# Down product of a mixture-of-experts layer in three f16 halves instead of f32, with the normalised tokens written by ScalarE

**Trace summary.** The page is one execution under the profiler, slowest core; times in us unless marked ns, Lnnn a source line. Parts: engine busy times, 40 slices in busy tenths (PEclk is TensorE's granted clock), DMA queues, the critical chain, the costliest instruction groups (busy, mean ns, idle before and its releaser), DMA issues.

```text
span 718.3 us, 17139 instructions
## 1 busy us (share of the span) xinstructions
PE 615.7 (86%) x5484; PEld 506.7 (71%) x5484; DVE 538.0 (75%) x1789; ACT 326.5 (45%) x821; POOL 441.9 (62%) x465
## 2 busy tenths in 40 slices
PE   2669558755067999999999999999999999999996
PEld 1321436644035888888898888888888888888873
DVE  8999987873645778877777777887777777788563
ACT  1582234433002444555555554455455555444563
POOL 6450088787577777776767666666666766676000
PEclk9765688997566999999999999999999999999999
DMA  9800011110133333333333333333333333333000
GB/s 259 268 1 0 3 45 42 51 42 29 28 103 104 105 113 113 112 111 96 111 103 103 88 103 96 103 96 103 103 96 103 103 99 92 92 108 104 9 9 12
DMA packets 45981, 62.15 MB, mean 87 GB/s; under 512 B 19939, under 2 KB 34872, under 8 KB 45944
## 3 DMA queue, kind: packets, MB, share of 16 engines
q0 software_dynamic: 18352, 46.26, 21.9%
q1 hardware_dynamic: 25778, 15.22, 7.5%
q10 hardware_dynamic: 1814, 0.20, 0.2%
HBM read 53.77 MB, written 7.89 MB: 86 GB/s over the span
## 4 chain that ended last, share of the span: by engine, by line
PE 69%; POOL 14%; DVE 8%; issue 5%; DMA 2%; ACT 1%; POOLq 0%; SPq 0%
PE py L1287 25%; PE ph L1278 18%; PE pagg L1213 15%; POOL rec_scratch L557 11%; DVE posf L749 3%; PE pagg L1225 3%; PE pmisc L1267 2%; POOL stage L582 2%; PE pmisc L1125 1%; PE pmisc L1258 1%; PE pagg L1233 1%; DMA stage<-h_scratch,gidx 1%; PE ptr L1251 1%; ACT wide L1096 1%; DVE w1p L722 1%
## 5 line engine op out<-in xcount | busy, mean ns | idle before, releaser
L582 POOL DMA_INDIRECT stage<-h_scratch,gidx x342 | 333.4, 975 | 142.4 <-issue 96.9
L1096 ACT ACTIVATE wide<-ph,b1T,fac 128x128 f32<-128x128 f32 (+1 forms) x400 | 157.9, 452 | 225.7 <-PE ph L1278 216.5
L1287 PE MATMUL py<-w2s,wide 128*128 128x256 f32 (+1 forms) x800 | 211.2, 387 | 3.5 <-ACT wide L1096 3.5
L1278 PEld LDWEIGHTS ph<-wide,w1p 128*128 128x128 f16 x2400 | 148.5, 98 | 30.2 <-ACT wide L1096 1.6
L1278 PE MATMUL ph<-wide,w1p 128*128 128x128 f16 (+1 forms) x2400 | 164.4, 218 | 0.0
L1213 PE MATMUL pagg<-stage 128*128 128x256 f16 x1026 | 152.4, 281 | 10.5 <-DMA stage<-h_scratch,gidx 9.7
L950 DVE SCALAR_TENSOR_TENSOR wide<-py,sm,wide 128x256 f32<-128x256 f32 (+1 forms) x200 | 96.0, 480 | 76.6 <-PE py L1287 75.1
L1287 PEld LDWEIGHTS py<-w2s,wide 128*128 128x128 f32 (+1 forms) x800 | 134.2, 188 | 20.2 <-ACT wide L1096 4.2
L1213 PEld LDWEIGHTS pagg<-stage 128*128 128x128 f16 x1026 | 106.8, 115 | 20.4 <-issue 11.7
L557 POOL DMA_INDIRECT rec_scratch<-cellrow,placeof x56 | 79.3, 1416 | 61.5 <-ACT cellrow L1027 44.8
L864 DVE TENSOR_TENSOR stage<-stage,recd 128x512 f16<-128x512 f16 x250 | 98.6, 420 | 2.4
(11 more groups left out here) (233 smaller groups left out, 709.9 us busy)
## 6 DMA issues: line engine op xcount, KB each, us to landing
stage<-h_scratch,gidx POOLq DMA_INDIRECT x342
xt<-in_x SPq DMA_DIRECT2D x1, 3072.0 KB
h_scratch<-hs SPq DMA_DIRECT2D x24, 128.0 KB, 1.7
out<-wide SPq DMA_DIRECT2D x24, 128.0 KB
w1s<-in_L_ffn_w SPq DMA_DIRECT2D x1, 2048.0 KB, 12.1
w2s<-in_L_ffn_w SPq DMA_DIRECT2D x1, 2048.0 KB, 11.5
rec_scratch<-w1p POOLq DMA_DIRECT2D x1, 929.0 KB, 9.1
rec_scratch<-cellrow,placeof POOLq DMA_INDIRECT x56
```

The costliest lines, as they stand in the source:

```text
L582: pool.indirect_dma_start(G[:, c, :, :].rearrange("p s d -> p (s d)"), None, h_dram[:, :], bass.IndirectOffsetOnAxis(ap=gidx[:, q, c:c + 1 ...
L1096: ins = a.activation(hT[:, e % 2, m, 0:tokens(b)], ph[e % 2][:, m * P:m * P + tokens(b)], ACT.Gelu, bias=b1T[:, e * KC + m:e * KC + m + 1] ...
L1278: ins = t.matmul(ph[e % 2][:, m * P:m * P + tokens(b)], lhsT=w1p[:, w, e, c, m * P:(m + 1) * P], rhs=x2p[:, q, r, c, 0:tokens(b)], start=( ...
L1287: ins = t.matmul(py[e % 2][0:tokens(b), 0:D], lhsT=hT[:, e % 2, m, 0:tokens(b)], rhs=w2s[:, e * KC + m, :], start=(m == 0), stop=(m == KC ...
```

**Timings so far.**

| what | value |
|---|---|
| time, median of three runs | 723.91 us |
| time of the profiled execution | 720.11 us |
| its span | 718.3 us |
| PE busy | 615.7 us (86%) |
| DVE busy | 538.0 us (75%) |
| ACT busy | 326.5 us (45%) |
| POOL busy | 441.9 us (62%) |
| mean granted clock of TensorE | 0.917 |

**Computes.**

```python
# x [3125, 256], 50000 edges (src sorted by draw, dst skewed to low numbers)
h = layernorm(x) @ weight                                # [3125, 256]
x = x + segment_sum(edge_weight[:, None] * h[dst], src, 3125) + b
t = layernorm(x)                                         # tokens
logits = t @ router_w.T                                  # 8 experts
rw, re = top_k(softmax(logits), 2);  rw = rw / sum(rw)
combine = zeros(N, 8).at[arange(N)[:, None], re].set(rw)
out = t
for e in range(8):
    hid = gelu(t @ w1[e] + b1[e], approximate=False)     # [3125, 256]
    out = out + combine[:, e:e+1] * (hid @ w2[e] + b2[e])
x = x + out
```

**Change tried.** The down weights `w2` and the experts' bias `b2` are scaled by powers of two and split into high and low f16 halves ahead of the pipeline; their bounds come from sums that ScalarE accumulates. In the pipeline ScalarE also writes the high half of each hidden activation (`hp[..., 0]`) and VectorE the low half, and the down product becomes three f16 products. The combining weights are split in the same way and the bias becomes two f16 products over 128 rows. The up product and its gelu run three experts ahead instead of two, and `hp` has four buffers. The normalised tokens are written by ScalarE with a scale and a shift, and VectorE only computes the shift. TensorE transposes the tokens ahead of the sums of that slot instead of behind them.

```diff
+        w2p = w1s[:, :, :].rearrange("p a n -> p (a n)").bitcast(f16).rearrange("p (s e c n) -> p s e c n", s=2, e=NE, c=KC)
...
+        hp = xt[:, 0:HB, :].rearrange("p a d -> p (a d)").bitcast(f16).rearrange("p (a s c n) -> p a s c n", a=HB, s=2, c=KC)
...
+            dve.wait_ge(s_b2hi, 1)
+            v.scalar_tensor_tensor(b2p[E0:E0 + NE, 1, :], b2s[E0:E0 + NE, :], fac[E0:E0 + NE, 7:8], b2p[E0:E0 + NE, 0, :], ALU.mult, ALU.subtract).then_inc(s_b2lo, 1)
+            dve.wait_ge(s_hi2, 1)
+            for e in range(NE):
+                v.tensor_tensor(w2p[:, 1, e, :, :], w2s[:, e * KC:(e + 1) * KC, :], w2p[:, 0, e, :, :], ALU.subtract).then_inc(s_split2, 1)
...
-                v.tensor_scalar(x2[:, q, :], x1[:, q, :], mv[:, q, 0:1], rstd[:, q, :], ALU.subtract, ALU.mult)\
-                 .then_inc(s_x2, 1)
+                v.scalar_tensor_tensor(shift[:, q, :], mv[:, q, 0:1], -1.0, rstd[:, q, :], ALU.mult, ALU.mult).then_inc(s_shift, 1)
...
+            def low_weights(b, q):
+
+                dve.wait_ge(s_cTc, b + 1)
+                v.scalar_tensor_tensor(combT[E1:E1 + NE, q, :], ptr[E1:E1 + NE, 256:256 + P], fac[E1:E1 + NE, 9:10], combT[E1:E1 + NE, q, :], ALU.mult, ALU.subtract)\
+                 .then_inc(s_cTlo, 1)
+
+            def low_hidden(b, e):
+
+                n = tokens(b)
+                dve.wait_ge(s_hhi, NE * b + e + 1)
+                v.scalar_tensor_tensor(hp[:, e % HB, 1, :, 0:n], hT[:, e % 2, :, 0:n], fac[:, 5:6], hp[:, e % HB, 0, :, 0:n],
+                                       ALU.mult, ALU.subtract).then_inc(s_hl, 1)
...
+                    if exp and e + 2 < NE:
+                        low_hidden(b - 2, e + 2)
+                    if mid and e + 2 >= NE:
+                        low_hidden(b - 1, e + 2 - NE)
                     if exp:
                         add_expert(b - 2, q, e)
+                    if exp and e == 1:
+                        low_weights(b - 2, q)
...
+            def norm_tokens(b, q):
+                act.wait_ge(s_shift, b + 1)
+                a.activation(x2[:, q, :], x1[:, q, :], ACT.Identity, bias=shift[:, q, :], scale=rstd[:, q, :]).then_inc(s_x2, 1)
...
             def hidden(b, e):
 
+                n = tokens(b)
                 act.wait_ge(s_h1, NE * b + e + 1)
-                wait(act, s_y, NE * b + e - 1)
+                wait(act, s_hl, NE * b + e - 1)
                 for m in range(KC):
-                    ins = a.activation(hT[:, e % 2, m, 0:tokens(b)], ph[e % 2][:, m * P:m * P + tokens(b)], ACT.Gelu,
+                    ins = a.activation(hT[:, e % 2, m, 0:n], ph[e % 2][:, m * P:m * P + n], ACT.Gelu,
                                        bias=b1T[:, e * KC + m:e * KC + m + 1], scale=fac[:, 3:4])
                 ins.then_inc(s_gelu, 1)
+                act.wait_ge(s_gelu, NE * b + e + 1)
+                wait(act, s_y, NE * b + e - HB + 1)
+                a.mul(hp[:, e % HB, 0, :, 0:n], hT[:, e % 2, :, 0:n], fac[:, 5:6]).then_inc(s_hhi, 1)
...
-                    if exp and e + 2 < NE:
-                        hidden(b - 2, e + 2)
+                    if exp and e + LA < NE:
+                        hidden(b - 2, e + LA)
...
             def bias(b, q):
-                pe.wait_ge(s_cTc, b + 1)
-                t.matmul(pmisc[:, 256:512], lhsT=combT[:, q, :], rhs=b2s[:, :], start=True, stop=True).then_inc(s_yb, 1)
+                pe.wait_ge(s_cTlo, b + 1)
+                t.matmul(pmisc[:, 256:512], lhsT=combT[:, q, :], rhs=b2p[:, 0, :], start=True, stop=False)
+                t.matmul(pmisc[:, 256:512], lhsT=combT[:, q, :], rhs=b2p[:, 1, :], start=False, stop=True).then_inc(s_yb, 1)
...
             def down(b, q, e):
-                pe.wait_ge(s_gelu, NE * b + e + 1)
+                pe.wait_ge(s_hl, NE * b + e + 1)
...
+                n = 0
                 for m in range(KC):
-                    ins = t.matmul(py[e % 2][0:tokens(b), 0:D], lhsT=hT[:, e % 2, m, 0:tokens(b)], rhs=w2s[:, e * KC + m, :],
-                                   start=(m == 0), stop=(m == KC - 1))
+                    for w, r in PARTS:
+                        n += 1
+                        ins = t.matmul(py[e % 2][0:tokens(b), 0:D], lhsT=hp[:, e % HB, r, m, 0:tokens(b)], rhs=w2p[:, w, e, m, :],
+                                       start=(n == 1), stop=(n == KC * len(PARTS)))
                 ins.then_inc(s_y, 1)
...
+                    if mid and e == 4:
+                        transpose_tokens(b - 1, 1 - q)
                     if agg:
                         aggregate(b, q, e)
-                    if mid and e == 4:
-                        transpose_tokens(b - 1, 1 - q)
```

More of the change, by code:

```diff
@@ L68, in build_gnn_moe @@
     KR = KD + KEYS
+    E0, E1 = 64, 96
+    LA = 3
+    HB = 4
     MIDDLE = 1562.0
@@ L155, in build_gnn_moe @@
         ipw = sb("ipw", [P, 3])
-        fac = sb("fac", [P, 5])
+        fac = sb("fac", [P, 11])
+        amax2 = sb("amax2", [P, 4])
+        amaxT2 = sb("amaxT2", [4, 1])
+        amaxd2 = sb("amaxd2", [4, 4])
+        pw2 = sb("pw2", [P, 4])
+        root = sb("root", [P, 1])
+        pw3 = sb("pw3", [P, 3])
+        ipw3 = sb("ipw3", [P, 3])
         b1n = sb("b1n", [NE * KC, P])
         b1T = sb("b1T", [P, NE * KC])
-        b2s = sb("b2s", [NE, D])
+        b2s = sb("b2s", [P, D])
+        b2p = sb("b2p", [P, 2, D], f16)
         st = sb("st", [P, 2, 6])
@@ L164, in build_gnn_moe @@
         tmp1 = sb("tmp1", [P, 2, 1])
+        shift = sb("shift", [P, 2, 1])
         sumx = sb("sumx", [P, LB])
@@ L211, in build_gnn_moe @@
         x2p = wide[:, 5, :, :].bitcast(f16).rearrange("p a (r c n) -> p a r c n", r=2, c=KC)
-        sm = sb("sm", [P, 2, 64])
+        hp = xt[:, 0:HB, :].rearrange("p a d -> p (a d)").bitcast(f16).rearrange("p (a s c n) -> p a s c n", a=HB, s=2, c=KC)
+        sm = sb("sm", [P, 2, 128])
         lg = sb("lg", [P, 2, NE])
         idx8 = sb("idx8", [P, 2, 8], u32)
-        combT = slots_k[0:NE, 0:2 * P].rearrange("e (a n) -> e a n", a=2)
+        combT = sb("combT", [P, 2, P], f16)
         pagg = [pb(f"pagg{i}", [P, 512]) for i in range(2)]
@@ L295, in build_gnn_moe @@
         s_split = sem("s_split")
+        s_sums2 = sem("s_sums2")
+        s_amaxT2 = sem("s_amaxT2")
+        s_amaxd2 = sem("s_amaxd2")
+        s_amaxb2 = sem("s_amaxb2")
+        s_fac2 = sem("s_fac2")
+        s_scaled2 = sem("s_scaled2")
+        s_hi2 = sem("s_hi2")
+        s_split2 = sem("s_split2")
+        s_b2hi = sem("s_b2hi")
+        s_b2lo = sem("s_b2lo")
+        s_cTlo = sem("s_cTlo")
+        s_hhi = sem("s_hhi")
+        s_hl = sem("s_hl")
         s_ovw = sem("s_ovw")
@@ L312, in build_gnn_moe @@
         s_x2 = sem("s_x2")
+        s_shift = sem("s_shift")
         s_x2T = sem("s_x2T")
@@ L428, in _ @@
             sp.dma_start(b1n[:, :], b1.rearrange("e (c k) -> (e c) k", k=P)).then_inc(s_w, 16)
-            sp.dma_start(b2s[:, :], b2).then_inc(s_w, 16)
+            sp.wait_ge(s_pads, 5)
+            sp.dma_start(b2s[E0:E0 + NE, :], b2).then_inc(s_w, 16)
+            sp.dma_start(b2s[E1:E1 + NE, :], b2).then_inc(s_w, 16)
             sp.dma_start(w2s[:, :, :], w2.rearrange("e (c k) n -> k (e c) n", k=P)).then_inc(s_w2, 16)
@@ L608, in _ @@
             v.memset(ew[96:P, last], 0.0).then_inc(s_pads, 1)
+            v.memset(amax2[:, :], 0.0).then_inc(s_pads, 1)
+            v.memset(b2s[:, :], 0.0).then_inc(s_pads, 1)
+            v.memset(sm[:, :, :], 0.0)
+            v.memset(combT[:, :, :], 0.0)
+            v.memset(b2p[:, :, :], 0.0)
             v.memset(posf[:, :], 65536.0)
@@ L789, in low_rows, with bounds, scales @@
                 v.tensor_tensor(table(h)[:, 1, :], htab[h % NH][:, 0:D], table(h)[:, 0, :], ALU.subtract).then_inc(s_hlo, 1)
+            def bounds():
+                dve.wait_ge(s_amaxT2, 1)
+                chain(v.reduce_max(amaxT2[:, :], pmisc[0:4, 0:P], AX.X))
+                v.tensor_scalar(amaxd2[:, :], ident[0:4, 0:4], amaxT2[:, :], None, ALU.mult).then_inc(s_amaxd2, 1)
+            def scales():
+                dve.wait_ge(s_amaxb2, 1)
+                chain(v.tensor_scalar(pw2[:, :], pmisc[:, P:P + 4], 1e-12, None, ALU.max))
+                chain(v.tensor_single_scalar(pw2[:, :].bitcast(i32), pw2[:, :].bitcast(i32), 0x7F800000, ALU.bitwise_and))
+                chain(v.tensor_single_scalar(root[:, :].bitcast(i32), pw2[:, 0:1].bitcast(i32), 1, ALU.arith_shift_right))
+                chain(v.tensor_scalar(root[:, :].bitcast(i32), root[:, :].bitcast(i32), 1.0, float(0x1FC00000), ALU.mult, ALU.add))
+                chain(v.tensor_scalar(root[:, :], root[:, :], 256.0, None, ALU.mult))
+                chain(v.scalar_tensor_tensor(root[:, :], pw2[:, 2:3], 2.0, root[:, :], ALU.mult, ALU.add))
+                chain(v.tensor_single_scalar(pw3[:, 0:1].bitcast(i32), root[:, :].bitcast(i32), 0x7F800000, ALU.bitwise_and))
+                chain(v.tensor_copy(pw3[:, 1:3], pw2[:, 1:4:2]))
```

(94 more changed lines are left out.)

2 lines of the change are left out of this document (1 added, 1 removed).

**Forecast.** VectorE was to replace TensorE as the limit, at 19.4 instead of 19.9 us a block: 0.5 us a block, 11 us in all, plus 2 us from the tail. Predicted 710 us, range 689 to 725.

**Outcome.** Run time went up by 9.0%.

The changed kernel takes 787.48 us (median of four runs, 786.55 to 791.33) against 723.27 us before (median of four runs too, 721.18 to 725.91): a ratio of 1.0896, 95% interval 1.0844 to 1.0948. The change makes the kernel 64 us slower.

A forecast was written before the change was run, and what follows sets the result against it.

The forecast's parts named there:

- TensorE's saving: Down product in each block: 0.66 us instead of 0.86 us, eight experts saving 1.6 us a block; TensorE alone then needs 18.1 us.
- VectorE's added work: In each block: eight low halves of 0.41 us, together 3.3 us, some 0.3 us for weights, less 0.25 us for normalisation.
- the stalls for ScalarE's exponentials: VectorE's waits in the pipeline, 9.5 us in 21 blocks, should fade, helping a block fall from 20.5 to 19.4 us.
- doesn't bind: ScalarE in the pipeline goes from 82.6 to about 110 of 160 us busy and does not limit the kernel.
- The rival: VectorE overlaps nothing and its stalls stay: 20.5 us a block, 14 us more, so 738 us; slower had chance 0.20.
- The tail without gathers: The kernel's tail, no longer with gathers, gains 2 us.
- the splitting of the weights: Ahead of the pipeline, splitting the down weights should fit under the scatter; no size given.

**Why the prediction was wrong.**

The prediction was 710 us (689 to 725), faster with a chance of 0.64; measured were 787.48 us, 8.96% slower. Point by point:

- **TensorE's saving was right.** It was put at 0.20 us for each down product (0.86 to 0.66 us). The timeline of the changed kernel has 0.66 us from start to start. All of TensorE's work was put at 18.1 us a block; a block at the full clock measured 18.3 us busy.
- **VectorE's added work was right, too.** Its busy time was 15.35 us a block (124.14 of 160 us, at 19.79 us a block), and the sum added 3.3 us for the low halves of the hidden activations, 0.3 us for the weights, and took 0.25 us off: 18.7 us. Measured are 18.6 us a block. The single low half lasts 0.48 us and not the 0.41 us of the sum, but the next operation starts after 0.40 us.
- **The step that failed** is how busy times were turned into a block's time: "the stalls for ScalarE's exponentials ... should fade once VectorE runs last", with 20.5 us a block as the most; measured are 22.42 us. VectorE did not run last, and the stalls did not fade. They grew from 9.5 us in 21 waits to 15.7 us in 19, and a new one of 32.7 us came, for ScalarE's high halves. VectorE is busy for 18.6 of 22.42 us a block. The sentence that ScalarE "doesn't bind" because it is busy for some 110 of 160 us (measured 105.8) asked the wrong question: an engine that is a third idle can still stand in the path.
- **What happens instead, and the main cause:** the round of one block is the limit. The sum of a block is taken and normalised on VectorE, transposed and multiplied on TensorE, goes through gelu and exponential on ScalarE, comes back to VectorE for the routing, and only behind that, in VectorE's order, stands the sum of the next block. Before, TensorE's own work filled a block's 19.8 us without a gap, and the round had slack: VectorE waited 2.7 us a block for TensorE. The halves of the hidden activations put ScalarE's 0.5 us and VectorE's 0.4 us into the round for each expert whose halves stand in it; with the rest of the change each leg but one grew by 0.25 to 0.87 us, and a block takes 22.42 instead of 19.79 us, 63 us over 24 blocks.
- **What shows it:** with the down product alone put back to f32 the kernel took 741.7 us, 46 us and 1.8 us a block less, though TensorE then has more work. With the exponential computed as a square, so that ScalarE loads no tables, it took 747.4 us, 1.56 us a block less of the 2.56 us taken off ScalarE; the same edit in the kernel before changed a block by 0.10 us. With VectorE's low halves cut to 8 columns, VectorE lost 1.8 us of work a block, the block only 0.56 us (772.3 us).
- **What doesn't carry it:** with the bias and the normalised tokens as before and the down product in halves the kernel took 790.8 us, 22.41 us a block. So TensorE's 59.8 us of waiting for the low weights and ScalarE's 56.0 us for the shift, the two longest waits in which an engine stood behind VectorE, aren't the main cause; they mark where the slack of the round came to lie. At the full clock a block of that kernel took 22.0 us against 22.5 us with the whole change, so the two parts cost at most some 0.5 us, and its many turns at a lower clock (23.0 to 23.3 us) hid that. With an f32 down product these two parts, the third expert of lead and the earlier transposes leave 0.8 us a block (20.61 us); how that divides between them was not measured.
- **The rival** stated for the other side, VectorE with full stalls at 20.5 us a block and 738 us, had the sign and not the mechanism; 22.42 us lies outside it.
- **Small terms.** The tail without gathers was to gain 2 us and lost 0.7 us; the splitting of the weights was to fit under the scatter, and it did: VectorE was done at 192.8 us and waited 1.0 us more for the records of the last scatter. The first sum came 2.8 us later in the profile all the same, but kernels with the same preparation had it between 215.9 and 220.6 us, so this difference can't be laid to the change.
- **What stays open:** ScalarE's high half was never taken out by itself. Of the 1.8 us a block that the f32 down product gave back (22.42 to 20.61 us) the length of VectorE's low halves accounts for some 0.56 us; how the rest divides between the high halves, the exchange between the two engines and the clock was not measured. The change with the old lead of two experts and the old place of the transposes was not run either. TensorE's lower clock (1.00 to 0.94) is a small part of the loss: the changed kernel's turns of 306 to 329, 419 to 442 and 556 to 578 us had 1.00 throughout and took 22.45, 22.49 and 22.49 us, against a mean of 22.66 us over the 21 full turns, so an estimate is 0.2 us a block. No run held the clock alone.

The Trainium skill ("ScalarE: Activation LUTs", What ACT_TABLE_LOAD costs) gives 1283 ns for the load of a table and some 1380 ns of draining beside it, 2.66 us a switch. The trace agrees with the first, 1.28 us. It doesn't show the second: ScalarE's high half ends at 435.03 us, the load starts at 435.04 us, and the exponential starts at 436.34 us. By the Trainium skill's figure two switches would take 5.3 us of ScalarE a block. In the kernel before, the exponential as a square took 20.5 us off ScalarE's busy time in the 160 us window (82.61 to 62.09 us), 2.56 us in each of its eight blocks, which is the two loads and nothing more; the measurement decides.

**What to carry to other kernels.**

In a software pipeline with fixed orders there are two bounds: each engine's busy time, and the time of one item's round through all engines until the next item may start behind it. Before an operation is moved from a full engine to idle ones, follow one item through the timeline and add up its legs without the waits for the full engine: what those waits leave is the slack of the round. Here it was 2.7 us a block on VectorE. Operations put on the round use the slack up first, and then they cost time, however idle their engine is. How much, only a run tells, since other paths lie close behind: 2.56 us taken off the round gave 1.56 us back, and 2.4 us taken off another leg gave 0.64 us. And a long wait in the list is a candidate, not a cause: put its reason back alone, and look whether the period moves, at the same clock.

**What the runs showed of the hardware that was not expected.**

The same gap of TensorE doesn't always have the same consequence for its clock. In two turns of the changed kernel, one after the other, TensorE waited 2.99 and 2.95 us for VectorE (the low half of the combining weights). After the first, its granted clock was 0.70 and then 0.50 (1.2 GHz), after the second it stayed at 1.00 (2.4 GHz). Stretches of the changed kernel (busy time of PE, PEld, DVE, ACT and POOL, then granted clock, DMA share and GB/s):

```profile
398.00:401.00 3.00, 1.01 (x16) 0.81 (x13) 2.96 (x11) 0.66 (x2) 2.24 (x3) 1.00 0.31 88
...
402.00:404.00 2.00, 2.00 (x15) 1.66 (x16) 1.84 (x9) 0.56 (x2) 1.20 (x1) 0.70 0.25 66
404.00:406.00 2.00, 2.00 (x12) 1.47 (x11) 1.86 (x11) 0.45 (x1) 0.00 (x0) 0.50 0.22 66
...
422.00:424.00 2.00, 0.00 (x0) 0.00 (x0) 2.00 (x7) 0.14 (x1) 1.39 (x3) 1.00 0.29 78
424.00:426.00 2.00, 1.39 (x12) 1.29 (x13) 1.78 (x8) 1.17 (x3) 1.70 (x2) 1.00 0.41 125
```

At the lower clock TensorE counts as busy for the whole of 404 to 406 us, with 12 matmuls; the six f16 matmuls of the down product there took 1.49 us instead of 0.82 us. A busy share of TensorE is to be read beside its clock.
